# An LSTM over 1024 steps: i's gate moved last and read unsummed, the loops written out, and f and g summed by scans

## The chip, the cores and the metric

The kernel runs on one core of a Trainium2 chip. The metric is device time in microseconds (us) of one execution, less is better; the median of several runs is given.

## What is computed

A residual LSTM layer: x + LSTM(x), with x of (2, 1024, 256), hidden size H = 256, a given first hidden state, fp32 throughout.

```python
xW = jnp.einsum('ntd,dg->ntg', x, Wx) + b        # (2, 1024, 1024)
def step(carry, xw_t):
    prev_h, prev_c = carry
    a = xw_t + prev_h @ Wh
    i, f, o = (jax.nn.sigmoid(a[:, k * H:(k + 1) * H]) for k in range(3))
    g = jnp.tanh(a[:, 3 * H:])
    next_c = f * prev_c + i * g
    next_h = o * jnp.tanh(next_c)
    return (next_h, next_c), next_h
```

Each step needs the h of the step before, so the 1024 steps follow each other.

## The kernel before

Layout: the 256 hidden units lie as M = 2 halves on 128 partitions, with B = 2 batch columns, so a gate is 128 x 4 values (N = 4). Time goes in R = 64 groups of U = 16 steps. Sigmoids are made from tanhs: the weights of f, i and o are halved, and sigmoid = (tanh + 1) / 2.

Precision: the recurrent weights, scaled by a power of two, are split into two fp16 parts (`w_hi`, `w_lo`), and so is h (`h_parts`). A gate is `w_lo` x h's high part + `w_hi` x h's high part + `w_hi` x h's low part, added up in PSUM. x's products are split into three bf16 parts (`xw_sb`), which TensorE adds to PSUM by a multiplication with an identity matrix (a "put").

A step t is the same everywhere (lines as in the profile):

- VectorE `h_high` (L462) makes h's high part from `o_gate` and the tanh of the cell; `h_whole` (L466) makes h in fp32, `h_low` (L472) the rest. `keep_cell` (L476) halves the cell.
- TensorE, `step`: on `h_hi_done` the low weights of f, of g (L219) and half of i's; on `h_lo_done` the high weights of f with both parts of h (L227), the other half of i's low ones, then the high weights of g and i together. g stands twice in its PSUM tile, on both sides of i, so that one addition and one tanh make (g, i, g). Then o (L235). That is 36 matmuls. After them come the puts of the next step's x for f (L197, L200), the input product of a later group (L241, one 128 x 128 block with 32 columns per step, fp32), the puts for g and i (L197, L200) and for o (L211), each when its tile has been read: 7 puts.
- f_ps and gi_ps hold the products with h's two parts side by side; VectorE adds them up with a reduction: `add_f` (L431), `add_gi` (L436).
- ScalarE, in its order: tanh of f (L317), of g, i, g (L319), of o straight from PSUM (L323), and later of the cell (L327). L319 writes where the scan reads.
- VectorE `carry` (L443) makes (tanh f + 1) x half the cell; `new_cell` (L450) is a scan over three pairs per value, which makes tanh(i) x g + g + carry; `open_o` (L454) makes the gate o.
- Besides, VectorE takes the input products out of PSUM (`input_whole`, L383, twice per group) and cuts them into parts (L395 to L412, five instructions per group, each over a whole group), and adds x to h once per group (L480).

Each engine runs its own program, in order, and waits on semaphores. TensorE and VectorE run the first R - AHEAD = 62 groups in a loop of one group per turn and have the rest written out; ScalarE loops over all 64 groups:

```python
            with pe.Fori(0, R - AHEAD) as r:
                for u in range(U):
                    step(r, u, True)
            for t in range((R - AHEAD) * U, T - 1):
                step(t // U, t % U, False)
```

Ahead of the loops, weights are scaled and split (ScalarE, and GpSimd for `w_lo`, L177), and x's first two groups are multiplied. Stores (SyncE) go out in four pieces.

Of the kernel before, what the change touches and what calls it, by code (L numbers as in the profile page):

```python
# [15 lines left out]
U = 16  # L16
AHEAD = 2
# [3 lines left out]
O, F, G, I = range(4)  # L21

G_AGAIN = 4
SLOTS = 5
H_BITS = 14
# [5 lines left out]
def lstm_residual(nc, x_p, h0_p, w_x, w_h, bias, out_p):  # L31
# [11 lines left out]
    with ExitStack() as ctx:  # L43
# [13 lines left out]
        w_lo = sb("w_lo", [P, M, 4 * H], F16)  # L57
        w_scaled = sb("w_scaled", [P, M, 4 * H])
# [6 lines left out]
        xw_sb = sb("xw_sb", [P, R, M, SLOTS, U, X_PARTS, B], BF16)  # L65
        xw_whole = sb("xw_whole", [P, C, U, B])
        xw_left = sb("xw_left", [P, C, U, B])
        ident = sb("ident", [P, P], BF16)
        h0_sb = sb("h0_sb", [P, M, B])
        h_parts = sb("h_parts", [P, M, 2, B], F16)  # L70
        h_ring = sb("h_ring", [P, U, M, B])
        tanh_f = sb("tanh_f", [P, N])
# [9 lines left out]
        gi_bank = bank("gi_ps")  # L82
        o_bank = bank("o_ps")
        f_sum_bank = bank("f_sum_ps")
        gi_sum_bank = bank("gi_sum_ps")
# [5 lines left out]
        f_ps = f_bank[:, 0:M * 2 * B].rearrange("p (m j s b) -> p m j s b", m=M, j=1, s=2)  # L91
        gi_ps = gi_bank[:, 0:M * 3 * 2 * B].rearrange("p (m j s b) -> p m j s b", m=M, j=3, s=2)
        o_ps = o_bank[:, 0:M * B].rearrange("p (m j b) -> p m j b", m=M, j=1)
        f_sum = f_sum_bank[:, 0:N]
        gi_sum = gi_sum_bank[:, 0:N * 3].rearrange("p (m j b) -> p m j b", m=M, j=3)
        scan_out = c_bank[:, 0:N * 3]
        cell = c_bank[:, 2:N * 3:3]
        tanh_c = tanh_c_bank[:, 0:N]
        scan_flat = scan_in[:].rearrange("p n e s -> p (n e s)")
# [3 lines left out]
        scan_gig = scan_in[:].rearrange("p n e s -> p n (e s)")[:, :, 1:4]  # L103
# [16 lines left out]
        w_lo_done = sem("w_lo_done")  # L120
        h0_scaled = sem("h0_scaled")
        cleared = sem("cleared")
        xw_done = sem("xw_done")
        xw_whole_done = sem("xw_whole_done")
        xw_part0_done = sem("xw_part0_done")
        xw_left_done = sem("xw_left_done")
        xw_part1_done = sem("xw_part1_done")
        xw_part2_done = sem("xw_part2_done")
        xw_cut = sem("xw_cut")
        f_done = sem("f_done")  # L130
        gi_done = sem("gi_done")
        o_done = sem("o_done")
        f_sum_done = sem("f_sum_done")
        gi_sum_done = sem("gi_sum_done")
        tanh_f_done = sem("tanh_f_done")
        tanh_gi_done = sem("tanh_gi_done")
        tanh_o_done = sem("tanh_o_done")
        carry_done = sem("carry_done")
        c_done = sem("c_done")
        c_half_done = sem("c_half_done")  # L140
        o_gate_done = sem("o_gate_done")
        tanh_c_done = sem("tanh_c_done")
# [41 lines left out]
        def gate_ps(m, g):  # L184

            if g == F:
                return f_ps[:, m]
            if g == I:
                return gi_ps[:, m, 1:2]
            return gi_ps[:, m, 0:3:2]  # L190

        @block.tensor
        def _(pe):
            def put_parts(ps, slots, r, u, start):

                of = xw_sb[:, r, :, slots, u]
                pe.matmul(ps.rearrange("p m j s b -> p m j (s b)"), ident[:],  # L197
                          of[:, :, :, 0:2].rearrange("p m j s b -> p m j (s b)"),
                          start=start, stop=False, skip_group_check=True)
                return pe.matmul(ps[:, :, :, 0], ident[:], of[:, :, :, 2], start=False, stop=not start,  # L200
                                 skip_group_check=True)

            def put_f(r, u, start):
                return put_parts(f_ps, slice(F, F + 1), r, u, start)

            def put_gi(r, u, start):
                return put_parts(gi_ps, slice(G, G_AGAIN + 1), r, u, start)

            def put_o(r, u, start):
                for part in range(X_PARTS):  # L210
                    mm = pe.matmul(o_ps, ident[:], xw_sb[:, r, :, O:O + 1, u, part], start=(start and part == 0),  # L211
                                   stop=(not start and part == X_PARTS - 1), skip_group_check=True)
                return mm

            def low_weights(g, halves=range(M)):
                for k in halves:
                    for m in range(M):
                        out = gate_ps(m, g)[:, :, 0]
                        pe.matmul(out, w_tile(w_lo, m, g, k), h_parts[:, k, 0:1].to_broadcast(out.shape),  # L219
                                  start=False, stop=False, skip_group_check=True)  # L220

            def high_weights(g):
                for k in range(M):
                    for m in range(M):
                        out = gate_ps(m, g).rearrange("p j s b -> p j (s b)")
                        both = h_parts[:, k].rearrange("p s b -> p (s b)")
                        mm = pe.matmul(out, w_tile(w_hi, m, g, k), both.unsqueeze(1).to_broadcast(out.shape),  # L227
                                       start=False, stop=(k == M - 1), skip_group_check=True)
                return mm

            def o_weights():
                for w, part in ((w_lo, 0), (w_hi, 0), (w_hi, 1)):
                    for k in range(M):
                        for m in range(M):
                            mm = pe.matmul(o_ps[:, m, 0], w_tile(w, m, O, k), h_parts[:, k, part],  # L235
                                           start=False, stop=(part == 1 and k == M - 1), skip_group_check=True)
                return mm
# [6 lines left out]
            def step(r, u, inputs):  # L244

                t = r * U + u
                r_next, u_next = r + (u + 1) // U, (u + 1) % U
                if u == U - 1:
                    pe.wait_ge(xw_cut, r + 2)
                pe.wait_ge(f_sum_done, t + 1)  # L250
                put_f(r_next, u_next, True)
                if inputs:

                    if u == 0:
                        pe.wait_ge(xw_whole_done, M * (r + AHEAD))
                    mm = input_product(u // KD, u % KD, bass.ds((r + AHEAD) * U + LAG, U), U)
                    if u >= U - M:
# [26 lines left out]
            for first, gates in ((F, (F,)), (G, (G, I)), (O, (O,))):  # L284
                for m in range(M):
                    for g in gates:
                        out = o_ps[:, m] if g == O else gate_ps(m, g)[:, :, 0]
                        for k in range(M):
                            pe.matmul(out, w_tile(wh_sb, m, g, k), h0_sb[:, k:k + 1].to_broadcast(out.shape),
                                      start=(m == 0 and g == first and k == 0), stop=False, skip_group_check=True)  # L290
            pe.wait_ge(ident_made, 2)
            pe.wait_ge(xw_cut, 1)
            put_f(0, 0, False).then_inc(f_done, 1)
            put_gi(0, 0, False).then_inc(gi_done, 1)
            put_o(0, 0, False).then_inc(o_done, 1)
            pe.wait_ge(w_lo_done, 1)
            pe.wait_ge(x_rest_in, 16)
            with pe.Fori(0, R - AHEAD) as r:
                for u in range(U):
                    step(r, u, True)  # L300
            for t in range((R - AHEAD) * U, T - 1):
                step(t // U, t % U, False)

        @block.scalar
        def _(act):
# [5 lines left out]

            unscale_reg = act.alloc_register("unscale_reg")
            act.load(unscale_reg, unscale[0:1, 0:1].bitcast(I32))

            def gate_tanhs(t):
                act.wait_ge(f_sum_done, t + 1)
                act.activation(tanh_f[:], f_sum, ACT.Tanh, scale=unscale_reg).then_inc(tanh_f_done, 1)  # L317
                act.wait_ge(gi_sum_done, t + 1)
                act.activation(scan_gig.rearrange("p (m b) e -> p m b e", b=B),  # L319
                               gi_sum.rearrange("p m j b -> p m b j"), ACT.Tanh, scale=unscale_reg)\  # L320
                   .then_inc(tanh_gi_done, 1)
                act.wait_ge(o_done, t + 1)
                act.activation(tanh_o[:], o_ps[:, :, 0], ACT.Tanh, scale=unscale_reg).then_inc(tanh_o_done, 1)  # L323
# [5 lines left out]
            act.wait_ge(cleared, 6)  # L329
            with act.Fori(0, R) as r:  # L330
                for u in range(U):
                    gate_tanhs(r * U + u)
                    cell_tanh(r * U + u)

        @block.vector
        def _(dve):
# [14 lines left out]
            dve.memset(scan_in[:, :, 2, 0], 1.0).then_inc(cleared, 1)  # L351
            dve.wait_ge(w_max_done, 1)
# [64 lines left out]
            for m in range(M):  # L417
                input_whole(first_ps[:, :, 0], m)
# [115 lines left out]
```

## Time and profile before

| | us |
|---|---|
| median of 3 runs (lowest, highest) | 1998.55 (1995.73, 1999.82) |
| the profiled execution | 2002.13 |
| its span, first to last instruction | 2000.3 |
| TensorE busy, matmuls | 1962.6 |
| VectorE busy | 1369.5 |
| ScalarE busy | 617.5 |

How to read it: a matmul's row shows the time from its start to its modelled end, and matmuls overlap, so a busy TensorE is not a full one. The granted TensorE clock is 1.00 throughout, its higher level (2.4 GHz). In rows in order of time, the bracket at the end tells how long the engine had been idle and what released it. The execution that was profiled took 3.6 us more than the median of the runs.

### The profile page before, as it was taken

The numbers are of one execution on the slowest core, as the hardware profiler recorded it, in microseconds if no ns is written. First come the engines' busy times: TensorE is split into PE (matmuls) and PEld (weight loads), VectorE is DVE, ScalarE is ACT, GpSimd is POOL, SyncE is SP. The second block draws the span as 40 slices with busy tenths as digits, with TensorE's granted clock in tenths as the row PEclk, the third lists the DMA queues.
The fourth block names the chain that finished last, engine by engine and source line by source line (L and its number), as shares of the span: only waits on it lengthen the run. The fifth ranks groups of instructions, "written<-read, shape, count | busy, mean of one in ns | idle before, by whom it ended". The sixth has DMA issues, their size and how long they took to land.

```text
span 2000.3 us, 119054 instructions
## 1 busy us (share of the span) xinstructions
PE 1962.6 (98%) x46044; PEld 1854.6 (93%) x46044; DVE 1369.5 (68%) x9747; ACT 617.5 (31%) x4099; POOL 5.1 (0%) x8
## 2 busy tenths in 40 slices
PE   7999999999999999999999999999999999999997
PEld 7999999999999999999999999999999999999986
DVE  5666666666666666666666666666666666666666
ACT  2333333333333333333333333333333333333332
POOL 1000000000000000000000000000000000000000
DMA  2000000000000000000000000000000000000000
GB/s 86 0 0 0 0 0 0 0 0 0 0 0 0 0 0 0 0 0 0 0 21 0 0 0 0 0 0 0 0 0 10 0 0 0 0 0 0 0 10 5
DMA packets 1719, 6.63 MB, mean 3 GB/s; under 512 B 416, under 2 KB 672, under 8 KB 1568
## 3 DMA queue, kind: packets, MB, share of 16 engines
q1 hardware_dynamic: 1696, 6.30, 0.8%
q8 instruction: 17, 0.28, 0.1%
q14 instruction: 6, 0.05, 0.0%
HBM read 4.20 MB, written 2.10 MB: 3 GB/s over the span
## 4 chain that ended last, share of the span: by engine, by line
PE 96%; issue 1%; DVE 1%; ACT 1%; POOLq 0%; DMA 0%; SPq 0%; POOL 0%; DVEq 0%
PE xw_ps L241 24%; PE o_ps L235 16%; PE f_ps L219 13%; PE gi_ps L227 11%; PE gi_ps L219 11%; PE o_ps L211 9%; PE f_ps L227 6%; PE f_ps L200 3%; PE f_ps L197 2%; PE gi_ps L197 1%; PE gi_ps L200 1%; POOLq L43 0%; DMA wh_sb<-w_h 0%; DVE c_ps L450 0%; DVE gi_sum_ps L436 0%
## 5 line engine op out<-in xcount | busy, mean ns | idle before, releaser
L241 PE MATMUL xw_ps<-x_sb,wx_sb 128*128 (+1 forms) x2016 | 618.9, 402 | 11.4 <-DVE wx_sb L338 6.7
L241 PEld LDWEIGHTS xw_ps<-x_sb,wx_sb 128*128 128x128 f32 x2016 | 520.8, 320 | 17.8 <-DVE wx_sb L338 6.7
L317 ACT ACTIVATE tanh_f<-f_sum_ps 128x4 f32<-128x4 f32 x1024 | 177.4, 173 | 1076.6 <-DVE f_sum_ps L431 1076.6
L219 PE MATMUL gi_ps<-h_parts,w_lo 128*128 128x4 f16 x8184 | 469.2, 166 | 0.0
L219 PEld LDWEIGHTS gi_ps<-h_parts,w_lo 128*128 128x128 f16 x8184 | 376.4, 104 | 0.0
L227 PE MATMUL gi_ps<-h_parts,w_hi 128*128 128x8 f16 x8184 | 360.8, 167 | 0.0
L235 PE MATMUL o_ps<-h_parts,w_hi 128*128 128x2 f16 x8184 | 359.8, 165 | 0.0
L211 PE MATMUL o_ps<-xw_sb,ident 128*128 (+1 forms) x3072 | 338.3, 177 | 2.5
L431 DVE TENSOR_REDUCE f_sum_ps<-f_ps 128x4 f32<-128x8 f32 x1024 | 178.6, 174 | 204.2 <-PE f_ps L227 180.6
L227 PEld LDWEIGHTS gi_ps<-h_parts,w_hi 128*128 128x128 f16 x8184 | 297.4, 104 | 0.0
L235 PEld LDWEIGHTS o_ps<-h_parts,w_hi 128*128 128x128 f16 x8184 | 297.4, 104 | 0.0
L197 PEld LDWEIGHTS gi_ps<-xw_sb,ident 128*128 128x128 bf16 x1024 | 292.2, 285 | 0.0
L219 PE MATMUL f_ps<-h_parts,w_lo 128*128 128x2 f16 x4092 | 272.2, 170 | 17.1 <-DVE h_parts L462 9.4
L450 DVE TENSOR_TENSOR_SCAN c_ps<-scan_in 128x12 f32<-128x12 f32 x1024 | 196.3, 192 | 128.0
L211 PEld LDWEIGHTS o_ps<-xw_sb,ident 128*128 128x128 bf16 x3072 | 257.8, 104 | 22.7 <-ACT tanh_o L323 5.2
L219 PEld LDWEIGHTS f_ps<-h_parts,w_lo 128*128 128x128 f16 x4092 | 190.5, 108 | 92.2 <-DVE h_parts L462 12.0
L462 DVE TENSOR_TENSOR h_parts<-o_gate,tanh_c_ps 128x4 f16<-128x4 f32 x1024 | 162.1, 158 | 160.8 <-ACT tanh_c_ps L327 160.8
L436 DVE TENSOR_REDUCE gi_sum_ps<-gi_ps 128x12 f32<-128x24 f32 x1024 | 196.0, 191 | 90.1
L227 PE MATMUL f_ps<-h_parts,w_hi 128*128 128x4 f16 x4092 | 252.0, 166 | 0.0
L235 PE MATMUL o_ps<-h_parts,w_lo 128*128 128x2 f16 x4092 | 250.6, 165 | 0.0
L319 ACT ACTIVATE scan_in<-gi_sum_ps 128x12 f32<-128x12 f32 x1024 | 187.8, 183 | 108.3
L327 ACT ACTIVATE tanh_c_ps<-c_ps 128x4 f32<-128x4 f32 x1024 | 161.8, 158 | 183.8 <-DVE c_ps L450 183.8
(57 smaller groups left out, 2658.4 us busy)
## 6 DMA issues: line engine op xcount, KB each, us to landing
x_sb<-x_p SPq DMA_DIRECT2D x1, 1984.0 KB, 11.1
wx_sb<-w_x SPq DMA_DIRECT2D x1, 1024.0 KB, 4.9
wh_sb<-w_h SPq DMA_DIRECT2D x1, 1024.0 KB, 6.7
out_p<-out_sb SPq DMA_DIRECT2D x1, 1020.0 KB, 4.0
out_p<-out_sb SPq DMA_DIRECT2D x1, 512.0 KB, 2.7
out_p<-out_sb SPq DMA_DIRECT2D x1, 448.0 KB, 2.5
out_p<-out_sb SPq DMA_DIRECT2D x1, 68.0 KB, 1.6
x_sb<-x_p SPq DMA_DIRECT2D x1, 64.0 KB, 4.7
```

Source lines behind the costliest of these rows:

```text
L197: pe.matmul(ps.rearrange("p m j s b -> p m j (s b)"), ident[:], of[:, :, :, 0:2].rearrange("p m j s b -> p m j (s b)"), start=start, stop= ...
L211: mm = pe.matmul(o_ps, ident[:], xw_sb[:, r, :, O:O + 1, u, part], start=(start and part == 0), stop=(not start and part == X_PARTS - 1), ...
L219: pe.matmul(out, w_tile(w_lo, m, g, k), h_parts[:, k, 0:1].to_broadcast(out.shape), start=False, stop=False, skip_group_check=True)
L227: mm = pe.matmul(out, w_tile(w_hi, m, g, k), both.unsqueeze(1).to_broadcast(out.shape), start=False, stop=(k == M - 1), skip_group_check=True)
L235: mm = pe.matmul(o_ps[:, m, 0], w_tile(w, m, O, k), h_parts[:, k, part], start=False, stop=(part == 1 and k == M - 1), skip_group_check=True)
L241: return pe.matmul(xw_ps[:, chunk * n * B:(chunk + 1) * n * B], w_tile(wx_sb, m, g, k), x_sb[:, ts, k, :], start=(k == 0), stop=(k == KD - 1))
L317: act.activation(tanh_f[:], f_sum, ACT.Tanh, scale=unscale_reg).then_inc(tanh_f_done, 1)
L319: act.activation(scan_gig.rearrange("p (m b) e -> p m b e", b=B), gi_sum.rearrange("p m j b -> p m b j"), ACT.Tanh, scale=unscale_reg)\
L431: dve.tensor_reduce(f_sum.rearrange("p (m b) -> p m b", b=B), f_ps[:, :, 0].rearrange("p m s b -> p m b s"), AX.X, ALU.add).then_inc(f_sum ...
L436: dve.tensor_reduce(gi_sum.rearrange("p m j b -> p (m j) b"), gi_ps.rearrange("p m j s b -> p (m j) b s"), AX.X, ALU.add).then_inc(gi_sum_ ...
L450: dve.tensor_tensor_scan(scan_out, scan_by, scan_plus, 0.0, ALU.mult, ALU.add).then_inc(c_done, 1)
L462: dve.tensor_tensor(h_parts[:, :, 0], o_gate[:], tanh_c.rearrange("p (m b) -> p m b", b=B), ALU.mult).then_inc(h_hi_done, 1)
```

## The change

- i gets a PSUM tile of its own, is computed after g, into one set of columns, and ScalarE takes its tanh straight from PSUM (`i_done`); o stands behind it. For this the low part of h meets a third copy of the weights, `w_last` = `w_hi` x 2^-13.
- h's high part is (tanh o + 1) x tanh of the cell, in one scalar_tensor_tensor, with a scale of its own, 2^13 smaller than before; its low part is made with one too.
- f and g keep two sets of product columns and x's parts side by side, three per value, and are summed by a scan with the factors 0, 2^-13 and 1. The tanh of f goes to PSUM; the tanh of g is written twice by a broadcast.
- The cell's scan waits for one semaphore (`cell_in_done`) that counts both its inputs.
- No engine has a loop; all steps are written out.
- x's products are taken out of PSUM by ScalarE (`input_sums`), every second step; VectorE cuts them half a group at a time.

The diff, cut to its core:

```diff
         def step(r, u, inputs):
...
             pe.wait_ge(f_sum_done, t + 1)
-            put_f(r_next, u_next, True)
+            put_beside(f_ps, F, u_next, True)
+            pe.wait_ge(g_sum_done, t + 1)
+            put_beside(g_ps, G, u_next, True)
             if inputs:
...
+                if t == 0:
+                    pe.wait_ge(xw_whole_done, 2 * M * AHEAD)
+                elif k == 0:
+                    pe.wait_ge(xw_read, C * r + chunk)
+                mm = input_product(chunk, k, slice((r + AHEAD) * U + LAG, (r + AHEAD + 1) * U + LAG), U)
...
-            pe.wait_ge(gi_sum_done, t + 1)
-            put_gi(r_next, u_next, True)
+            pe.wait_ge(cell_in_done, 2 * (t + 1))
+            put_one(i_ps, I, u_next, True)
             pe.wait_ge(tanh_o_done, t + 1)
-            put_o(r_next, u_next, True)
+            put_one(o_ps, O, u_next, True)
             pe.wait_ge(h_hi_done, t + 1)
-            low_weights(F)
-            low_weights(G)
-            low_weights(I, range(1))
+            low_weights(f_ps, F)
+            low_weights(g_ps, G)
+            high_part(i_ps, w_hi, I, halves=range(1))
             pe.wait_ge(h_lo_done, t + 1)
-            high_weights(F).then_inc(f_done, 1)
-            low_weights(I, range(1, M))
-            high_weights(G)
-            high_weights(I).then_inc(gi_done, 1)
-            o_weights().then_inc(o_done, 1)
+            both_parts(f_ps, F).then_inc(f_done, 1)
+            both_parts(g_ps, G).then_inc(g_done, 1)
+            high_part(i_ps, w_hi, I, halves=range(1, M))
+            high_part(i_ps, w_lo, I)
+            low_part(i_ps, I).then_inc(i_done, 1)
+            high_part(o_ps, w_hi, O)
+            high_part(o_ps, w_lo, O)
+            low_part(o_ps, O).then_inc(o_done, 1)
...
-            with pe.Fori(0, R - AHEAD) as r:
-                for u in range(U):
-                    step(r, u, True)
-            for t in range((R - AHEAD) * U, T - 1):
-                step(t // U, t % U, False)
+            for t in range(T - 1):
+                step(t // U, t % U, t < (R - AHEAD) * U)
...
         def gate_tanhs(t):
             act.wait_ge(f_sum_done, t + 1)
-            act.activation(tanh_f[:], f_sum, ACT.Tanh, scale=unscale_reg).then_inc(tanh_f_done, 1)
-            act.wait_ge(gi_sum_done, t + 1)
-            act.activation(scan_gig.rearrange("p (m b) e -> p m b e", b=B),
-                           gi_sum.rearrange("p m j b -> p m b j"), ACT.Tanh, scale=unscale_reg)\
-               .then_inc(tanh_gi_done, 1)
+            act.activation(tanh_f, f_sum, ACT.Tanh, scale=unscale_reg).then_inc(tanh_f_done, 1)
+            act.wait_ge(g_sum_done, t + 1)
+            act.activation(scan_g, g_sum.unsqueeze(2).to_broadcast(scan_g.shape), ACT.Tanh, scale=unscale_reg)\
+               .then_inc(tanh_g_done, 1)
+            act.wait_ge(i_done, t + 1)
+            act.activation(scan_i, i_ps.rearrange("p m j b -> p (m j b)"), ACT.Tanh, scale=unscale_reg)\
+               .then_inc(cell_in_done, 1)
             act.wait_ge(o_done, t + 1)
...
+        def input_sums(n):
+            r, chunk = divmod(n, C)
+            act.wait_ge(xw_done, 1 + n + 1)
+            act.activation(xw_whole[:, r + AHEAD, :, chunk], xw_ps[:, chunk * UB:(chunk + 1) * UB]
+                           .rearrange("p (q n) -> p q n", q=2),
+                           ACT.Identity, bias=bias_sb[:, chunk:chunk + 1], scale=scale_a[:, 0:1]).then_inc(xw_read, 1)
...
-        with act.Fori(0, R) as r:
-            for u in range(U):
-                gate_tanhs(r * U + u)
-                cell_tanh(r * U + u)
+        for t in range(T):
+            if t >= KD and t % KD == 0 and t // KD <= C * (R - AHEAD):
+                input_sums(t // KD - 1)
+            gate_tanhs(t)
+            cell_tanh(t)
...
         def add_f(t):
             dve.wait_ge(f_done, t + 1)
-            dve.tensor_reduce(f_sum.rearrange("p (m b) -> p m b", b=B), f_ps[:, :, 0].rearrange("p m s b -> p m b s"),
-                              AX.X, ALU.add).then_inc(f_sum_done, 1)
+            dve.tensor_tensor_scan(f_sums, sum_flat, f_cols, 0.0, ALU.mult, ALU.add).then_inc(f_sum_done, 1)
...
         def h_high(t):
             dve.wait_ge(tanh_c_done, t + 1)
-            dve.wait_ge(o_gate_done, t + 1)
-            dve.tensor_tensor(h_parts[:, :, 0], o_gate[:], tanh_c.rearrange("p (m b) -> p m b", b=B),
-                              ALU.mult).then_inc(h_hi_done, 1)
+            dve.scalar_tensor_tensor(out=h_parts[:, :, 1], in0=tanh_o[:], scalar=1.0,
+                                     in1=tanh_c.rearrange("p (m b) -> p m b", b=B),
+                                     op0=ALU.add, op1=ALU.mult).then_inc(h_hi_done, 1)
...
-            dve.tensor_tensor(h_parts[:, :, 1], h_ring[:, (u + LAG) % U], h_parts[:, :, 0],
-                              ALU.subtract).then_inc(h_lo_done, 1)
+            dve.scalar_tensor_tensor(out=h_parts[:, :, 0], in0=h_parts[:, :, 1], scalar=-H_LOW,
+                                     in1=h_ring[:, (u + LAG) % U], op0=ALU.mult, op1=ALU.add).then_inc(h_lo_done, 1)
...
+        for t in range(T):
+            r, u = divmod(t, U)
+            add_f(t)
+            add_g(t)
+            carry(t)
+            new_cell(t)
+            open_o(t)
+            h_high(t)
+            h_whole(u, t)
+            h_low(u, t)
+            keep_cell(t)
+
+            if u < len(CUTS):
+                CUTS[u](r, 1)
+            if r < R - 1 and HALF <= u < HALF + len(CUTS):
+                CUTS[u - HALF](r + 1, 0)
+            if u == U - 1 - LAG:
+                add_x(r * U, U)
```

`put_beside` is two matmuls with the identity, `put_one` three; `low_weights`, `both_parts` and `low_part` are four matmuls each, `high_part` two per half. That makes 40 matmuls and 10 puts per step.

## Rows read from the trace of the kernel before

**Rows 1.** The page: engines' busy time over the whole span; the chain of waits, by engine.

```profile
PE 1962.6 (98%) x46044; PEld 1854.6 (93%) x46044; DVE 1369.5 (68%) x9747; ACT 617.5 (31%) x4099; POOL 5.1 (0%) x8
...
PE 96%; issue 1%; DVE 1%; ACT 1%; POOLq 0%; DMA 0%; SPq 0%; POOL 0%; DVEq 0%
```

**Rows 2.** One step in order of time: start us, busy us, engine, line, operation.

```profile
1000.72 0.16 DVE L462 TENSOR_TENSOR h_parts<-o_gate,tanh_c_ps 128x4 f16<-128x4 f32 x1 [0.15 <-ACT tanh_c_ps L327]
...
1000.93 0.27 PE L219 MATMUL f_ps<-h_parts,w_lo 128*128 128x2 f16 x4
1000.98 0.16 DVE L472 TENSOR_TENSOR h_parts<-h_ring,h_parts 128x4 f16<-128x4 f32 x1
...
1001.22 0.25 PE L227 MATMUL f_ps<-h_parts,w_hi 128*128 128x4 f16 x4
...
1001.38 0.35 PE L227 MATMUL gi_ps<-h_parts,w_hi 128*128 128x8 f16 x8
1001.51 0.17 DVE L431 TENSOR_REDUCE f_sum_ps<-f_ps 128x4 f32<-128x8 f32 x1 [0.29 <-PE f_ps L227]
...
1001.72 0.17 ACT L317 ACTIVATE tanh_f<-f_sum_ps 128x4 f32<-128x4 f32 x1 [1.03 <-DVE f_sum_ps L431]
1001.77 0.19 DVE L436 TENSOR_REDUCE gi_sum_ps<-gi_ps 128x12 f32<-128x24 f32 x1
...
1001.92 0.17 DVE L443 SCALAR_TENSOR_TENSOR scan_in<-tanh_f,c_half 128x4 f32<-128x4 f32 x1
...
1001.99 0.61 PE L241 MATMUL xw_ps<-x_sb,wx_sb 128*128 x2
1002.00 0.18 ACT L319 ACTIVATE scan_in<-gi_sum_ps 128x12 f32<-128x12 f32 x1
1002.09 0.17 ACT L323 ACTIVATE tanh_o<-o_ps 128x4 f32<-128x4 f32 x1
...
1002.22 0.19 DVE L450 TENSOR_TENSOR_SCAN c_ps<-scan_in 128x12 f32<-128x12 f32 x1
1002.32 0.16 DVE L454 TENSOR_SCALAR o_gate<-tanh_o 128x4 f32<-128x4 f32 x1
1002.42 0.21 PE L197 MATMUL gi_ps<-xw_sb,ident 128*128 x1
...
1002.44 0.16 ACT L327 ACTIVATE tanh_c_ps<-c_ps 128x4 f32<-128x4 f32 x1 [0.18 <-DVE c_ps L450]
...
1002.50 0.34 PE L211 MATMUL o_ps<-xw_sb,ident 128*128 x3
1002.63 0.16 DVE L462 TENSOR_TENSOR h_parts<-o_gate,tanh_c_ps 128x4 f16<-128x4 f32 x1 [0.16 <-ACT tanh_c_ps L327]
```

**Rows 3.** The last 31 steps, without loop and input products, in order of time: `h_high` on VectorE.

```profile
1947.39 0.16 DVE L462 TENSOR_TENSOR h_parts<-o_gate,tanh_c_ps 128x4 f16<-128x4 f32 x1 [0.16 <-ACT tanh_c_ps L327]
...
1949.65 0.16 DVE L462 TENSOR_TENSOR h_parts<-o_gate,tanh_c_ps 128x4 f16<-128x4 f32 x1 [0.50 <-ACT tanh_c_ps L327]
...
1993.94 0.16 DVE L462 TENSOR_TENSOR h_parts<-o_gate,tanh_c_ps 128x4 f16<-128x4 f32 x1 [0.47 <-ACT tanh_c_ps L327]
...
1995.85 0.16 DVE L462 TENSOR_TENSOR h_parts<-o_gate,tanh_c_ps 128x4 f16<-128x4 f32 x1 [0.16 <-ACT tanh_c_ps L327]
```

**Rows 4.** Around a turn of the loop, in order of time: `h_high` on VectorE.

```profile
1010.28 0.16 DVE L462 TENSOR_TENSOR h_parts<-o_gate,tanh_c_ps 128x4 f16<-128x4 f32 x1 [0.16 <-ACT tanh_c_ps L327]
...
1012.24 0.16 DVE L462 TENSOR_TENSOR h_parts<-o_gate,tanh_c_ps 128x4 f16<-128x4 f32 x1 [0.16 <-ACT tanh_c_ps L327]
...
1014.38 0.16 DVE L462 TENSOR_TENSOR h_parts<-o_gate,tanh_c_ps 128x4 f16<-128x4 f32 x1 [0.16 <-ACT tanh_c_ps L327]
```

**Rows 5.** DMA from 1936 to 2000 us, the last 31 steps: queue, kind: packets, MB, share.

```profile
q8 instruction: 11, 0.18, 1.2%
...
q14 instruction: 3, 0.02, 0.1%
```

**Rows 6.** The first step, in order of time, on TensorE.

```profile
24.11 0.19 PE L197 MATMUL f_ps<-xw_sb,ident 128*128 x1 [3.41 <-POOL w_lo L177]
```

More of the change, by code:

```diff
@@ L16 @@
 U = 16
+HALF = U // 2
 AHEAD = 2
@@ L57, in lstm_residual @@
         w_lo = sb("w_lo", [P, M, 4 * H], F16)
+        w_last = sb("w_last", [P, M, 2, H], F16)
         w_scaled = sb("w_scaled", [P, M, 4 * H])
@@ L182, in w_tile, with put_beside @@
             return w[:, k, at:at + P]
[L184 to L190, printed above, removed]
         @block.tensor
         def _(pe):
[L194 to L209, printed above, removed]
+            def put_beside(ps, g, u, start):
+                x = xw_sb[:, :, u // HALF, g, u % HALF]
+                pe.matmul(ps[:, :, 1:3], ident[:], x[:, :, 0:2], start=start, stop=False, skip_group_check=True)
+                return pe.matmul(ps[:, :, 2], ident[:], x[:, :, 2], start=False, stop=not start, skip_group_check=True)
@@ L210, in put_o, with put_one, low_weights @@
+            def put_one(ps, g, u, start):
                 for part in range(X_PARTS):
-                    mm = pe.matmul(o_ps, ident[:], xw_sb[:, r, :, O:O + 1, u, part], start=(start and part == 0),
+                    mm = pe.matmul(ps, ident[:], xw_sb[:, :, u // HALF, g:g + 1, u % HALF, part], start=(start and part == 0),
                                    stop=(not start and part == X_PARTS - 1), skip_group_check=True)
                 return mm
-            def low_weights(g, halves=range(M)):
+            def low_weights(ps, g):
+                for k in range(M):
+                    for m in range(M):
+                        pe.matmul(ps[:, m, 1], w_tile(w_lo, m, g, k), h_parts[:, k, 1],
+                                  start=False, stop=False, skip_group_check=True)
@@ L216, in low_weights, with both_parts, high_part @@
+            def both_parts(ps, g):
+                for k in range(M):
+                    for m in range(M):
+                        mm = pe.matmul(ps[:, m, 0:2], w_tile(w_hi, m, g, k), h_parts[:, k],
+                                       start=False, stop=(k == M - 1), skip_group_check=True)
+                return mm
+            def high_part(ps, w, g, halves=range(M)):
                 for k in halves:
                     for m in range(M):
-                        out = gate_ps(m, g)[:, :, 0]
@@ L219, in low_weights, with low_part @@
[L219 removed]
+                        pe.matmul(ps[:, m, 0], w_tile(w, m, g, k), h_parts[:, k, 1],
                                   start=False, stop=False, skip_group_check=True)
[L222 removed]
+            def low_part(ps, g):
                 for k in range(M):
                     for m in range(M):
[L225 to L227 removed]
+                        mm = pe.matmul(ps[:, m, 0], w_last[:, k, [O, I].index(g), m * P:(m + 1) * P], h_parts[:, k, 0],
@@ L228, in high_weights @@
                                        start=False, stop=(k == M - 1), skip_group_check=True)
[L229 to L236, printed above, removed]
@@ L414, in _ @@
-            CUTS = [cut_part0, cut_left, cut_part1, cut_part2, g_again]
+                for q in range(2):
+                    dve.scalar_tensor_tensor(out=xw_whole[:, r, q, half],
+                                             in0=ps[:, half, q * HALF * B:(q + 1) * HALF * B], scalar=scale_a[:, 0:1],
+                                             in1=bias_sb[:, half].unsqueeze(2).to_broadcast([P, 4, HALF * B]),
+                                             op0=ALU.mult, op1=ALU.add).then_inc(xw_whole_done, 1)
@@ L478, in add_x @@
             def add_x(at, n):
-                out, x = (a[:, bass.ds(at, n)].rearrange("p t m b -> p (t m b)") for a in (out_sb, x_sb))
+                out, x = (a[:, at:at + n].rearrange("p t m b -> p (t m b)") for a in (out_sb, x_sb))
                 dve.scalar_tensor_tensor(out=out, in0=h_ring[:, 0:n].rearrange("p u m b -> p (u m b)"),
-                                         scalar=2.0 ** -H_BITS, in1=x, op0=ALU.mult, op1=ALU.add)\
+                                         scalar=0.5 / H_LOW, in1=x, op0=ALU.mult, op1=ALU.add)\
                    .then_inc(out_done, 1)
-            def group(r, cut_next, inputs):
-                for u in range(U):
-                    t = r * U + u
-                    add_f(t)
-                    add_gi(t)
-                    carry(t)
-                    new_cell(t)
-                    open_o(t)
-                    h_high(t)
-                    h_whole(u)
-                    h_low(u, t)
-                    keep_cell(t)
-                    if inputs and u >= U - M:
-                        m = u - (U - M)
-                        dve.wait_ge(xw_done, M * r + m + 2)
-                        input_whole(group_ps, m)
-                    if cut_next and u % 2 and u // 2 < len(CUTS):
-                        CUTS[u // 2](r + 1)
-                    if u == U - 1 - LAG:
-                        add_x(r * U, U)
-            with dve.Fori(0, R - AHEAD) as r:
-                group(r, True, True)
-            group(R - 2, True, False)
-            group(R - 1, False, False)
+            for t in range(T):
[15 more added lines that the diff above has]
+                    add_x(r * U, U)
             add_x(T, LAG)
```

176 lines of the change are left out of this document (92 added, 84 removed).

## The prediction

> **What bounds the kernel now.** I read the page first: TensorE is busy for 98% of the span, and the chain of waits puts 96% on it [rows 1]. That invites the reading "TensorE has too much to do". The order of time inside one step tells otherwise [rows 2]. The reader should follow one step from `h_high` (L462, 1000.72) to the next (1002.63): 1.91 us, in seven handoffs. `h_high` to the first recurrent matmul 0.21; ten matmuls with the high part of h 0.29, to 1001.22; fourteen more, the last one's own 0.17 and the handoff to VectorE, which adds up g and i (L436, 1001.77), 0.55; to the tanh of g and i (L319) 0.23; to the scan that makes the cell (L450) 0.22; to its tanh (L327) 0.22; to `h_high` 0.19. These make the 1.91. Matmuls follow each other every 0.027 us (six between 1001.22 and 1001.38), however many columns they have, while each one is shown as busy for 0.17; so overlapped records fill TensorE's row even where it could take more. The proof is at the end of the program, where steps have no input product: there, too, one step takes 1995.85 - 1993.94 = 1.91 us [rows 3]. The period is a ring of latencies; TensorE's input products and the puts of the next step's x lie beside it.
>
> Two things come on top. At each turn of the loop two steps are long: 1.96 and 2.14 instead of 1.91 [rows 4], 0.28 us, times R - AHEAD = 62 turns, 17 us. And in the last 31 steps, written out without a loop, VectorE twice waited 0.50 and 0.47 us ahead of `h_high` where 0.16 is normal [rows 2, 3], while instruction packets arrived [rows 5].
>
> **The ring after the change**, counted from `h_high` = 0, with the present place in brackets.
> - `h_high` becomes a scalar_tensor_tensor. Nearest rows: L443 of that kind 0.17, L472 a tensor_tensor 0.16, so +0.00 to +0.01; I take +0.004. It no longer waits for `o_gate`, which was ready early anyway: nothing.
> - The ten matmuls ahead of the wait for h's low part stay ten. `h_low` becomes a scalar_tensor_tensor too: L472 began at 0.26, took 0.16, and its matmul began at 0.50, with hardly 0.02 to spare, so at most 0.01 is lost; I take 0.
> - Four f matmuls, then f's sum at 0.79 (0.79). It is a scan of 12 values instead of a reduction of 8. The only scan on record, L450 over 12 values, takes 0.19; the reductions take 0.17 (8 values) and 0.19 (24). I take 0.19; bounds 0.16 (cheapest VectorE row, L454) and 0.25 (0.19 and a third more, since a scan that reads PSUM is not on record).
> - tanh of f at 0.79 + 0.19 + 0.04 (handoff of L431 to L317) = 1.02. It now writes PSUM as L327 does: 0.16 instead of 0.17. `carry` at 1.02 + 0.16 + 0.03 = 1.21, ready for the scan at 1.21 + 0.17 + 0.03 = 1.41.
> - g's four matmuls follow f's at once, so g is summed at 0.79 + 4 x 0.027 = 0.90 (g and i together: 1.05); VectorE can start then, as L454 starts 0.10 behind L450. tanh of g at 0.90 + 0.19 + 0.04 = 1.13.
> - i has no sum: 10 further matmuls, ready for ScalarE at 0.90 + 0.27 = 1.17. ScalarE starts the next instruction 0.09 behind the last (L319, L323), so i's tanh starts at 1.13 + 0.09 = 1.22. **This queue, not i's matmuls, is late last.** 1.22 + 0.17 + 0.03 = 1.42, and the ways of f (1.41) and i (1.42) meet within 0.01.
> - The scan thus starts at 1.43 (1.50) with the longer `h_high` in, the cell's tanh at 1.65, the next `h_high` at 1.84 to 1.85.
> - o's 12 matmuls end the stream: its tanh at 1.17 + 0.32 = 1.49, before the cell's at 1.65; `open_o` at 1.49 + 0.17 + 0.03 = 1.69, and `h_high` could follow at 1.79. 0.06 of slack.
>
> **TensorE** gets 40 recurrent matmuls per step for 36 and 10 puts for 7. Its own ring: 0.21 + 0.29 + 30 x 0.027 = 1.31; four puts 0.11, 1.42; the input product, from 0.04 later until the next put can start (1001.99 to 1002.42), 0.47, 1.89; six puts 0.16, 2.05. The next step's matmuls want to start at 1.85 + 0.21 = 2.06. So TensorE fits with 0.01 to spare: the slack that it had is spent. I take 1.85 for the step, gain 0.062, times 1023 steps: **-63 us**. Bounds: 1.82 (sums as cheap as 0.16) and 1.91 (sums of 0.25, or puts that don't stream).
>
> **Hidden work.** The split of the inputs moves to ScalarE (`input_sums`, every second step of the first 62 groups): it stands ahead of the tanh of f, where ScalarE is idle for 1.03 us (L317), and an instruction there takes 0.16 to 0.18; if that cover went, it would cost some 0.2 us in 496 steps. VectorE loses two additions per group, and its cuts are halved and put behind `keep_cell`, where it idles for 0.29 ahead of f's sum (L431); today's cuts of twice the size lie there too. At the start, `w_last` costs ScalarE two copies, and TensorE waits for `w_lo` from GpSimd for 3.41 us anyway [rows 6]. Stores are untouched.
>
> **Loops and code.** The loops' 17 us go: **-17 us**. In return all code is read once, as in the last 31 steps. The two stalls there cost 0.50 - 0.16 = 0.34 and 0.31 and lie 44.3 us, 23 steps, apart [rows 3], with 9.5 working instructions a step [rows 1] and, by the code, two that only wait (ahead of L450 and L462): some 11. The change leaves 9.6, so one stall per 27 steps, 38 in all; ScalarE, now also without a loop, issues some 5.2, so some 20 more. Three small-queue packets against two stalls [rows 5] leave room for twice as many. Bounds: none exposed, 0, and 120 x 0.34 = 41 us. With the ways of f, g and i so close, few places of the step hide 0.34; I take three quarters of 58: **+15 us**. So the end of the loops by itself is worth about nothing.
> The trace thus shows that a turn of the loop costs 0.28, and that a step of straight code costs 0.3 more where code arrives at a bad place. The Trainium skill (Runtime: NRT & Kernel Launch, Instruction fetch mechanics) says that crossing from one block of code into the next is mostly hidden, and that it is taken branches which can stall the fetching, a reason to write loops out. By that rule the turns' 17 us are gained in full and the +15 is 0. No run so far shows such a crossing that is hidden for sure; the two that can be seen were not.
>
> **Sum.** The profiled execution took 2002.1 us for its span of 2000.3: 2002.1 - 63 - 17 + 15 = 1937. The median of the runs, 1998.55, lies 3.6 below that execution: 1933.5, said as 1934.
>
> **Rivals.**
> 1. *Code is free* (the rule above): ring as forecast, no exposed stall, 1934 - 15 = 1919. For it: no visible stall of TensorE's packets. Against: both stalls [rows 3]. Chance 0.17.
> 2. *A new bound eats the step's gain*: TensorE, with 0.01 to spare, has puts that come every 0.033 instead of 0.027 (ten of them: +0.06; L211's three take 0.34 together in the loop), or a PSUM scan takes 0.25. Step 1.90: 1023 x 0.05 = 51 us back, 1985. For it: TensorE's slack. Against: in straight code nothing on TensorE has to compute addresses. Chance 0.17.
> 3. *TensorE starves for code*, slower than before. In the last 31 steps, 43 matmuls each (36 + 7), its queue took 11 packets [rows 5], 121 matmuls a packet; 1023 steps of 52 need 440. If each held the ring up as VectorE's did, 440 x 0.34 = 150 us: 2084. It turns slower from (63 + 17 - 15) / 440 = 0.15 us a packet. For it: the loop brought none of these packets and TensorE has lost its slack. Against: with 11 packets in 31 steps only two steps were long, and both waits stand on VectorE. Chance 0.07.
> 4. *The change doesn't do what it says*: ScalarE's tanh of o stands ahead of the cell's tanh. If o were ready 0.15 later than reckoned, the ring would go by o, and i's early start would be worth nothing: step 1.91, about 1996. Chance 0.04.
>
> **Numbers.** Forecast 0.55, rivals 0.17, 0.17, 0.07, 0.04. The range goes from rival 1 with a step of 1.83 (1919 - 20 = 1899, said as 1900) to a little beyond rival 2 (1988); it leaves out rivals 3 and 4, 0.11, and some 0.08 at the ends of the others. Under 0.2%, 4 us, can't be told from no change. Faster 0.88; slower 0.09 (rival 3, and the worst of rivals 2 and 4); same 0.03.
>
> **What would show it.** `h_high` to `h_high` 1.85 in undisturbed steps; f's sum at 0.79, g's at 0.90, tanh of i at 1.22 right behind g's, the cell's scan at 1.43; sums of 0.19; no long step at multiples of 16; stalls of 0.3 in front of VectorE or ScalarE instructions, some 60 to 120, none on TensorE. Wrong: a matmul stream that reaches the wait for `h_high` late, i's tanh waiting for matmuls instead of g, sums over 0.22, or a period that hangs on input products (steps with them longer than the last 31).

## The result and the profile after

The changed kernel takes 1887.68 us (median of 4 runs, 1887.01 to 1887.72) where the kernel before takes 1997.24 (4 runs): a ratio of 0.9449, interval 0.9433 to 0.9466. The forecast was 1934, in a range from 1900 to 1988.

The page, engines' busy time and the queues that bring code, answers to [rows 1, 5]:

```profile
PE 1869.9 (99%) x53210; PEld 1864.4 (99%) x53210; DVE 1377.7 (73%) x9822; ACT 863.8 (46%) x5621; POOL 5.8 (0%) x8
...
q8 instruction: 416, 6.82, 1.5%
...
q14 instruction: 121, 0.99, 0.2%
```

TensorE is at 99% (98% before), with 7166 more matmuls in 115 us less. All code is now fetched once: 416 and 121 packets. One step in order of time (start us, busy us, engine, line) answers to [rows 2]:

```profile
1001.20 0.16 DVE L491 SCALAR_TENSOR_TENSOR h_parts<-tanh_o,tanh_c_ps 128x4 f16<-128x4 f32 x1
...
1001.70 0.25 PE L221 MATMUL f_ps<-h_parts,w_hi 128*128 128x4 f16 x4
...
1001.98 0.19 DVE L466 TENSOR_TENSOR_SCAN f_sum_ps<-sum_by,f_ps 128x12 f32<-128x12 f32 x1 [0.15 <-PE f_ps L221]
...
1002.07 0.24 PE L234 MATMUL i_ps<-h_parts,w_last 128*128 128x2 f16 x4
1002.09 0.18 DVE L470 TENSOR_TENSOR_SCAN tanh_c_ps<-sum_by,g_ps 128x12 f32<-128x12 f32 x1
...
1002.20 0.16 ACT L330 ACTIVATE f_sum_ps<-f_sum_ps 128x4 f32<-128x4 f32 x1 [1.04 <-DVE f_sum_ps L466]
...
1002.31 0.18 ACT L332 ACTIVATE scan_in<-tanh_c_ps 128x8 f32<-128x8 f32 x1
...
1002.38 0.17 ACT L335 ACTIVATE scan_in<-i_ps 128x4 f32<-128x4 f32 x1
...
1002.39 0.24 PE L234 MATMUL o_ps<-h_parts,w_last 128*128 128x2 f16 x4
1002.39 0.17 DVE L475 SCALAR_TENSOR_TENSOR scan_in<-f_sum_ps,c_half 128x4 f32<-128x4 f32 x1
...
1002.59 0.19 DVE L482 TENSOR_TENSOR_SCAN c_ps<-scan_in 128x12 f32<-128x12 f32 x1
...
1002.67 0.17 ACT L338 ACTIVATE tanh_o<-o_ps 128x4 f32<-128x4 f32 x1
1002.82 0.16 ACT L343 ACTIVATE tanh_c_ps<-c_ps 128x4 f32<-128x4 f32 x1
...
1002.88 0.17 DVE L486 TENSOR_SCALAR o_gate<-tanh_o 128x4 f32<-128x4 f32 x1
1003.01 0.16 DVE L491 SCALAR_TENSOR_TENSOR h_parts<-tanh_o,tanh_c_ps 128x4 f16<-128x4 f32 x1
...
1003.08 0.16 DVE L497 TENSOR_TENSOR h_ring<-o_gate,tanh_c_ps 128x4 f32<-128x4 f32 x1
...
1003.14 0.22 PE L208 MATMUL o_ps<-xw_sb,ident 128*128 128x4 bf16 x3
...
1003.23 0.27 PE L215 MATMUL f_ps<-h_parts,w_lo 128*128 128x2 f16 x4
...
1003.28 0.16 DVE L503 SCALAR_TENSOR_TENSOR h_parts<-h_parts,h_ring 128x4 f16<-128x4 f16 x1
```

`h_high` (L491) comes 1.81 after the last one. Counted from that: f's sum (L466) 0.78, g's (L470) 0.89, tanh of f 1.00, of g 1.11, of i (L335) 1.18, `carry` (L475) 1.19, the cell's scan 1.39, its tanh 1.62; over many steps the medians lie 0.01 later. Steps take 1.818 on average, with the input product or, in the last 31, without. Below, a step is called long when it exceeds the usual one of its kernel by more than 0.04. Beyond the first, no step of the changed kernel is long: neither turns [rows 4] nor stalls [rows 3] are left.

Of the 115 us by which the span is shorter, the step gives (1.912 - 1.818) x 1023 = 96, the turns and stalls of before 18, the start 1.

### The profile page after: what moved, and what is told of

The parts are those of the page before. It is cut to its first block, busy times and chain, and to the rows that moved or that the text cites. A ratio compares the mean times of both kernels' runs of the same rounds, so it can differ in the third digit from the quotient of the medians.

```text
span 1885.2 us, 122051 instructions
## 1 busy us (share of the span) xinstructions
PE 1869.9 (99%) x53210; PEld 1864.4 (99%) x53210; DVE 1377.7 (73%) x9822; ACT 863.8 (46%) x5621; POOL 5.8 (0%) x8
## 4 chain that ended last, share of the span: by engine, by line
PE 98%; DVE 1%; issue 0%; DMA 0%; ACT 0%; POOLq 0%; SPq 0%; POOL 0%; DVEq 0%
PE xw_ps L240 25%; PE o_ps L228 12%; PE i_ps L228 11%; PE f_ps L215 7%; PE f_ps L221 6%; PE o_ps L234 6%; PE g_ps L221 6%; PE i_ps L234 6%; PE g_ps L215 6%; PE o_ps L208 4%; PE i_ps L208 3%; PE f_ps L203 2%; PE g_ps L203 2%; PE f_ps L204 1%; PE g_ps L204 1%
## 5 line engine op out<-in xcount | busy, mean ns | idle before, releaser
L240 PE MATMUL xw_ps<-x_sb,wx_sb 128*128 128x32 f32 (+1 forms) x2016 | 616.6, 401 | 6.6 <-DVE wx_sb L364 6.6
L228 PE MATMUL i_ps<-h_parts,w_hi 128*128 128x2 f16 x4092 | 392.2, 165 | 0.0
L208 PEld LDWEIGHTS i_ps<-xw_sb,ident 128*128 128x128 bf16 x3072 | 372.9, 174 | 0.0
L466 DVE TENSOR_TENSOR_SCAN f_sum_ps<-sum_by,f_ps 128x12 f32<-128x12 f32 x1024 | 190.7, 186 | 209.9 <-PE f_ps L221 182.2
L228 PEld LDWEIGHTS i_ps<-h_parts,w_hi 128*128 128x128 f16 x4092 | 267.3, 104 | 0.0
L475 DVE SCALAR_TENSOR_TENSOR scan_in<-f_sum_ps,c_half 128x4 f32<-128x4 f32 x1024 | 169.8, 166 | 120.3 <-ACT f_sum_ps L330 0.2
L221 PE MATMUL g_ps<-h_parts,w_hi 128*128 128x4 f16 x4092 | 253.4, 168 | 0.0
L208 PE MATMUL i_ps<-xw_sb,ident 128*128 128x4 bf16 x3072 | 251.7, 175 | 0.0
L215 PE MATMUL g_ps<-h_parts,w_lo 128*128 128x2 f16 x4092 | 251.7, 166 | 0.0
L228 PE MATMUL i_ps<-h_parts,w_lo 128*128 128x2 f16 x4092 | 250.7, 165 | 0.0
L234 PE MATMUL o_ps<-h_parts,w_last 128*128 128x2 f16 x4092 | 250.7, 165 | 0.0
L234 PE MATMUL i_ps<-h_parts,w_last 128*128 128x2 f16 x4092 | 250.7, 165 | 0.0
```

Source lines behind the costliest of these rows:

```text
L208: mm = pe.matmul(ps, ident[:], xw_sb[:, :, u // HALF, g:g + 1, u % HALF, part], start=(start and part == 0), stop=(not start and part == X ...
L215: pe.matmul(ps[:, m, 1], w_tile(w_lo, m, g, k), h_parts[:, k, 1], start=False, stop=False, skip_group_check=True)
L221: mm = pe.matmul(ps[:, m, 0:2], w_tile(w_hi, m, g, k), h_parts[:, k], start=False, stop=(k == M - 1), skip_group_check=True)
L228: pe.matmul(ps[:, m, 0], w_tile(w, m, g, k), h_parts[:, k, 1], start=False, stop=False, skip_group_check=True)
L234: mm = pe.matmul(ps[:, m, 0], w_last[:, k, [O, I].index(g), m * P:(m + 1) * P], h_parts[:, k, 0], start=False, stop=(k == M - 1), skip_gro ...
L240: return pe.matmul(xw_ps[:, chunk * n * B:(chunk + 1) * n * B], w_tile(wx_sb, m, g, k), x_sb[:, ts, k, :], start=(k == 0), stop=(k == KD - 1))
```

## Experiments

Each ratio is against the kernel before, run in turn on the same chip. That one took 2000 to 2003 us there, and the changed kernel 1890.67:

> The changed kernel itself, unaltered, beside the three others: 1888 if this chip's before takes 1997, 1890 to 1894 if it takes 2001 to 2003, as in the batches of the other experiments.

Measured: 0.9439 (0.9426 to 0.9452), 1.820 per step, as expected. The other variants of the changed kernel are read against 1890.7; some 3 us of such a difference can come from the batch, as the kernel before differed by that much between batches.

**What the loops and the code cost.** TensorE's steps alone written out, in the kernel before:

```diff
-            with pe.Fori(0, R - AHEAD) as r:
-                for u in range(U):
-                    step(r, u, True)
-            for t in range((R - AHEAD) * U, T - 1):
-                step(t // U, t % U, False)
+            for t in range(T - 1):
+                step(t // U, t % U, t < (R - AHEAD) * U)
```

> The kernel before with TensorE's steps written out, VectorE and ScalarE looping as before. Theory A (code in straight line is free, and most of a turn's 0.27 us is VectorE's own branch and registers): the long steps at the turns stay at 0.2 us or more each, the time falls by under 5 us, to some 1993. Theory B (a turn costs because TensorE's branch stalls it): the long steps vanish, 62 x 0.27 = 17 us less, 1981. Theory C (code arriving for TensorE holds the step up, 0.15 us or more for each of some 370 packets): slower, over 2035.

Measured: 1989.06, ratio 0.9929 (0.9915 to 0.9942), 14 us less: theory B for the greater part. Of the 0.28 per turn, 0.05 is left. So TensorE's turn was most of it. Beside the turns, the only long steps are the two of the last 31 [rows 3], so TensorE's code packets, 360 of them, cost nothing that a step shows.

All engines written out (VectorE's and ScalarE's loops replaced by Python's `for` likewise):

> The kernel before with no loop on any engine and nothing else changed. Theory A (code is free where an engine never loops; the two stalls of 0.3 us in the last 31 steps come from having left a loop): no step longer than 1.95 us, 17 us less, 1981. Theory B (my prediction: a stall of 0.3 us at some 45 to 90 places of VectorE's straight code and 20 to 40 of ScalarE's): steps of 2.2 us some 45 times or more, the gain of 17 us is given back, 1990 to 2000.

Measured: 1994.2, ratio 0.9955 (0.9941 to 0.9969). 43 steps are long, by 0.05 to 0.37 and by 8.8 us together. So theory B, my prediction's, holds in kind and in the time, but only about half of the 17 us is given back, and the instructions that start late are all VectorE's, none ScalarE's. Beside `h_high` they are, among others, `h_whole` and `open_o`; the waits for which no other releaser was found, in total, times, longest:

```profile
DVE h_ring L462 <- issue: 1.5, 8, 0.2
DVE o_gate L450 <- issue: 1.4, 8, 0.2
```

What the changed kernel lacks beside loops are instructions of VectorE that only wait: in these kernels an instruction carries one wait, and a second one stands in the trace as a record of its own, as ahead of L450 and L462 in the kernel before. So the written-out kernel once more, with two semaphores shared:

```diff
-                dve.wait_ge(tanh_gi_done, t + 1)
-                dve.wait_ge(carry_done, t + 1)
+                dve.wait_ge(cell_in_done, 2 * (t + 1))
...
-                dve.wait_ge(tanh_c_done, t + 1)
-                dve.wait_ge(o_gate_done, t + 1)
+                dve.wait_ge(h_in_done, 2 * (t + 1))
...
```

> The kernel before with no loop, as in the second experiment (1994, 43 long steps, 8.8 us), and with each instruction of VectorE waiting for one semaphore: both inputs of the cell's scan count up one, the cell's tanh and the gate o another. So VectorE has no instruction that only waits. Theory A (code arriving holds VectorE up only where its sequencer stands at an instruction that only waits, since else it has handed the next instructions on): no long step, 9 us less than the second experiment against the same before, a ratio of 0.991. Theory B (the stalls belong to straight code of this length or to ScalarE): 40 or more long steps remain, ratio 0.9955.

Measured: 1985.51, ratio 0.9914 (0.99 to 0.9927), and no long step: theory A in what it forecast. The waits for the cell's tanh ahead of `h_high`, in total, times, longest; first the written-out kernel, then the one with shared semaphores:

```profile
DVE h_parts L458 <- ACT tanh_c_ps L324: 162.8, 1016, 0.5
```

```profile
DVE h_parts L457 <- ACT tanh_c_ps L325: 160.6, 1024, 0.2
```

The longest falls from 0.5 to 0.2, which is the normal one. And the reverse, one wait more in the changed kernel:

```diff
         def h_high(t):
+            dve.wait_ge(tanh_o_done, t + 1)
             dve.wait_ge(tanh_c_done, t + 1)
```

> The changed kernel with one more wait ahead of h_high, for the tanh of o, which open_o has already waited for: an instruction that only waits and never comes last. Theory A (it makes VectorE's sequencer stand until the tanh of o is there, and code that arrives then comes late): the usual step as now, 1.82, and 20 to 80 long steps, 5 to 20 us more than the changed kernel. Theory B (a wait that is over costs nothing): no long step, the changed kernel's time within 3.

Measured: 1964.82, ratio 0.9809 (0.9794 to 0.9824). 23 long steps besides the first, 6.5 us together, as theory A says; but the usual step grew too, to 1.887, which neither had. The reason is in the trace: of the two waits it is the one for the cell's tanh that got an instruction of its own, and that one does come last.

In order of time, the cell's tanh and `h_high`; then waits of `h_high`, `h_whole` and `h_low` that no other engine ended:

```profile
1002.81 0.16 ACT L343 ACTIVATE tanh_c_ps<-c_ps 128x4 f32<-128x4 f32 x1
...
1003.07 0.16 DVE L492 SCALAR_TENSOR_TENSOR h_parts<-tanh_o,tanh_c_ps 128x4 f16<-128x4 f32 x1
```

```profile
DVE h_parts L492 <- issue: 3.1, 8, 0.4
...
DVE h_ring L498 <- issue: 1.9, 8, 0.2
...
DVE h_parts L504 <- DVE h_ring L498: 1.4, 7, 0.2
```

From tanh to `h_high` 0.26 instead of 0.19 (1002.82 to 1003.01 above): an instruction that only waits costs 0.07 where it ends last. The long delays stand in the three VectorE instructions behind it (8, 8 and 7 of them), and nowhere else.

The trace also says which 23 steps. By count, a packet on the small code queue (q14) holds 128 instructions: VectorE and ScalarE have 15458 records in the changed kernel, and 121 packets arrive. Counted in VectorE's records, every instruction that starts late in this run lies a multiple of 128 behind the first one that does, at a crossing from one stretch of 128 into the next. Here 23 of the 85 crossings fall on `h_high`, `h_whole` or `h_low`, and exactly these make their steps long, by some 0.35, 0.32 and 0.16; in the changed kernel, too, 23 crossings fall on these three, and none is seen. In the kernel written out without shared semaphores, 43 of 92 crossings fall on the scan, `open_o`, the second waiting instruction, `h_high`, `h_whole` or `h_low`, and these are its 43 long steps. None of these delays had a small-queue packet under way: the last had landed 1.6 us or more before the late instruction started, the next one started behind it. So what shows is the crossing, where an instruction that only waits lies just ahead of it, and not code that is still arriving, as theory A puts it.

**The high part of h.** Made from o's gate again, with the scale moved to the whole h:

```diff
-            dve.scalar_tensor_tensor(out=h_parts[:, :, 1], in0=tanh_o[:], scalar=1.0, in1=tanh_c..., op0=ALU.add, op1=ALU.mult)
+            dve.wait_ge(o_gate_done, t + 1)
+            dve.tensor_tensor(h_parts[:, :, 1], o_gate[:], tanh_c..., ALU.mult)
...
```

> The changed kernel with the high part of h made from the gate o again (tensor_tensor of o_gate and the cell's tanh, waiting for both), the scale moved to the whole h. My prediction's term (making h_high from both tanhs is worth nothing, since o_gate is ready early anyway): 1888 within 8. Theory B (o now comes so late that its gate ends 0.04 us behind the cell's tanh, at 1.69 + 0.17 + 0.03 = 1.89 against 1.81 for h_high): every step 0.07 to 0.08 longer, 1960 to 1970.

Measured: 2039.77, ratio 1.0181 (1.0165 to 1.0196), slower than the kernel before: 1.960 per step, 0.14 more where theory B allows half of that, and 23 long steps besides the first. The second wait is in it, so once more with one shared semaphore:

> The third experiment (high part of h from the gate o, 1.960 per step, 24 long steps) with one shared semaphore in place of two waits. Theory A (0.07 of its 0.14 is the gate's lateness, 0.066 the start behind an instruction that only waits): 1.89 per step, no long steps, 1960 to 1966. Theory B (the gate's lateness costs all of it): 1.96, 2030 or more.

Measured: 1960.9, ratio 0.9793 (0.9778 to 0.9808), 1.887 per step, no long step but the first. Theory A: 0.07 is the gate, 0.07 the instruction that only waits. Without the one-instruction `h_high`, o's place at the end would have cost 70 us of the gain.

**i.** Summed by a third scan, as f and g are (i gets the functions that f and g use, `put_beside`, `low_weights` and `both_parts`, and an `add_i` behind `add_g`):

> The changed kernel with i's products in three columns per value and summed by a third scan, as f and g are: 8 recurrent matmuls and 2 puts for i instead of 12 and 3. Theory A (leaving out i's sum shortens the ring): i's matmuls are ready 0.107 earlier, at 1.06, the third scan and its handoff take 0.22, i's tanh starts at 1.28 instead of 1.19, the step is 1.90, 1970 to 1980. Theory B (TensorE's stream is the bound, and five matmuls less give back what the sum costs): under 1888, or 1888 within 10.

Measured: 1972.52, ratio 0.9859 (0.9844 to 0.9874), 1.900 per step: theory A. In order of time, the sums of g and i, their tanhs and the cell's scan:

```profile
1001.93 0.19 DVE L472 TENSOR_TENSOR_SCAN tanh_c_ps<-sum_by,g_ps 128x12 f32<-128x12 f32 x1
...
1002.09 0.19 DVE L476 TENSOR_TENSOR_SCAN c_ps<-sum_by,i_ps 128x12 f32<-128x12 f32 x1
...
1002.15 0.18 ACT L334 ACTIVATE scan_in<-tanh_c_ps 128x8 f32<-128x8 f32 x1
...
1002.31 0.18 ACT L337 ACTIVATE scan_in<-c_ps 128x4 f32<-128x4 f32 x1
...
1002.52 0.19 DVE L488 TENSOR_TENSOR_SCAN c_ps<-scan_in 128x12 f32<-128x12 f32 x1
```

i's tanh comes 0.16 behind g's instead of 0.07, waiting for the sum that starts 0.16 behind g's. Reading i unsummed is worth 82 us, though it costs TensorE five matmuls. Then i's last four matmuls behind o's first four:

> The changed kernel with o's first four matmuls ahead of i's last four, so that i is ready 0.107 us later and o no later than now. Theory A (i's tanh waits for g's tanh on ScalarE's queue, with 0.03 of slack against its matmuls): the step grows by 0.107 - 0.03 = 0.08, to 1.90, 1966. Theory B (i's matmuls have 0.1 or more to spare, as f's way sets the step): 1888 within 5. Theory C (i's matmuls already set the step): +0.107, 1997.

Measured: 1965.18, ratio 0.9823 (0.9808 to 0.9838), 1.894 per step: theory A. In order of time, i's last matmuls, the tanhs of g and i:

```profile
1001.84 0.24 PE L234 MATMUL i_ps<-h_parts,w_last 128*128 128x2 f16 x4
...
1001.98 0.18 ACT L332 ACTIVATE scan_in<-tanh_c_ps 128x8 f32<-128x8 f32 x1
...
1002.12 0.18 ACT L335 ACTIVATE scan_in<-i_ps 128x4 f32<-128x4 f32 x1
```

Now i's tanh follows its matmuls, which end at 2.08, by 0.04. They end 0.107 later than in the changed kernel, and the step grew by 0.074; so i's matmuls had 0.03 to spare.

**Sums.** Reductions for scans (the factor 2^-13 left out):

```diff
-            dve.tensor_tensor_scan(f_sums, sum_flat, f_cols, 0.0, ALU.mult, ALU.add)
+            dve.tensor_reduce(f_sum, f_cols.rearrange("p (n s) -> p n s", s=X_PARTS), AX.X, ALU.add)
...
```

> The changed kernel with f and g summed by a reduction over the three columns in place of the scan. It leaves out the factor 2^-13 on the low part's column. Theory A (a scan of 12 costs 0.186 and a reduction about 0.178, and both f's and g's ways set the step): 0.008 less per step, 1880. Theory B (the sums are not what the step hangs on, or cost the same): 1888 within 3. Theory C (a reduction is the dearest operation of VectorE): some 0.02 more per step, over 1900.

Measured: 1890.09, ratio 0.9436 (0.9423 to 0.9449), 1.820 per step: theory B, no difference. The reductions do take 0.179 and the scans 0.186; but `h_whole` (L497) starts 0.081 behind `h_high` instead of 0.076, and h's low part and f's sum, which follow from it, come 0.008 later. `h_whole` waits for o's gate, which in the changed kernel ends at 1003.05, 0.03 ahead of it (1003.08). So as soon as the ways of f and g get shorter, o's way, through its gate and `h_whole` to `h_low`, sets the step.

**TensorE's slack.** Two more matmuls behind the puts for o:

> The changed kernel with two more matmuls per step on TensorE, which add zeros to o's tile behind the puts for o. Theory A (TensorE's own stream fills the step with 0.01 to spare): the step grows by 2 x 0.027 - 0.01 = 0.04 in the 992 steps with input products and not at all in the last 31; 1925 to 1940. Theory B (the ring of latencies alone sets the step, and TensorE has 0.06 or more to spare): 1888 within 5.

Measured: 1910.11, ratio 0.955 (0.9535 to 0.9564); 1.841 per step, in the last 31 1.820. In order of time, `h_high` and the first matmuls that use it:

```profile
1002.76 0.16 DVE L495 SCALAR_TENSOR_TENSOR h_parts<-tanh_o,tanh_c_ps 128x4 f16<-128x4 f32 x1
...
1003.02 0.25 PE L216 MATMUL f_ps<-h_parts,w_lo 128*128 128x2 f16 x4
```

They start 0.26 behind `h_high` instead of 0.22 (1003.01 to 1003.23): now TensorE comes late. Two matmuls of 0.027 cost 0.021, so 0.03 was to spare, not 0.01: theory A in kind, with a time below its range.

**ScalarE's spacing.** The tanh of g with an address of one dimension more:

> The changed kernel with the tanh of g addressed as (halves, batch, copy) instead of (values, copy); the same 8 results. In the kernel before, ScalarE started 0.094 us behind an instruction of that shape, in the changed one 0.073 behind g's. Theory A (the added dimension is what cost the 0.02): i's tanh at 0.094 behind g's, the step longer by 0.02, 1908. Theory B (it has to do with something else, the next instruction or how long i's data were ready): 0.073 stays, 1888 within 3.

Measured: 1890.33, ratio 0.9448 (0.9435 to 0.9461), 0.074 between the two tanhs: theory B. What I took for ScalarE's pace was something else, and the trace of before says what; TensorE's last matmuls for o there:

```profile
1001.70 0.35 PE L235 MATMUL o_ps<-h_parts,w_hi 128*128 128x2 f16 x8
```

They end at 1002.05, and 0.04 later, at 1002.09, the tanh of o begins [rows 2]: it waited for its matmuls, not for the instruction ahead of it.

## Why the prediction was wrong

The median missed by 46 us. The sum had 1937 for a profiled execution, and 1887.0 was measured: 33 of these 50 lie in the step (96 us gained, 63 forecast), 15 in the code, 2 in the turns and the start. 4 come back in the medians: the sum took off 3.6, as the profiled execution of the kernel before lay above its median, while the changed kernel's median lies 0.7 above its own. The direction was right, and so were the places of f, g and i in the ring.

- *"Loops and code", -17 and +15.* The turns' 17 us are real: 18 in the experiment with shared semaphores. The +15 failed. I took two stalls of the last 31 steps for a property of straight code, and missed that the change takes away what exposes them: by its one semaphore for the scan and its `h_high` without the gate, VectorE has no instruction left that only waits. Nor did the two stalls come while packets arrived, as the prediction had it: the next small-queue packet started 0.7 us behind each late `h_high`. In the kernel before, written out, straight code did cost 8.8 us, all on VectorE; of the 20 stalls forecast for ScalarE none came. Rival 1 was right about the time of this part. The Trainium skill (Runtime: NRT & Kernel Launch, Instruction fetch mechanics) calls the cost of crossing from one block of code into the next mostly hidden. That holds in the changed kernel, 537 packets without a long step beyond the first, and fails for 43 of VectorE's 92 crossings in the kernel before, written out; what decides here is the instruction that only waits. Why, was not measured. A guess that would fit: VectorE has its next instructions handed on by the time it crosses, except just behind an instruction that only waits. The Trainium skill (Advanced Engine Details and Errata, Engine Queue Depths) gives ScalarE and VectorE queues of 8; no run here shows that depth.
- *"ScalarE starts the next instruction 0.09 behind the last".* Mis-sized: 0.07. I read L319 and L323 as a queue without asking when o's data were ready. Tanh of i at 1.18 to 1.19 instead of 1.22.
- *The step of 1.85.* f's sum at 0.79 and g's at 0.90 came as forecast (0.78 to 0.79, 0.89 to 0.90), and a sum took 0.186. The ways of f and i still meet, at 1.39 to 1.40 instead of 1.42, mostly for i's 0.03: about half of the 33 us. The other half is rounding. The prediction's own terms, 1.42 + 0.004 + 0.22 + 0.19, make 1.834, and it took 1.85. The bound of 1.82 was named, but for sums of 0.16, which did not come; and the range stopped at 1.83, too short for a sum of seven handoffs rounded to 0.01, over 1023 steps.
- *"`h_high` no longer waits for `o_gate`: nothing".* Wrong as a price: 70 us. The gate was early before; o at the end of the stream makes it late (1.69 + 0.17 + 0.03 = 1.89, by numbers that the prediction has). The sum didn't suffer, as the change has both halves.
- *o: "0.06 of slack".* That counted o's way to `h_high` alone. o's gate also feeds `h_whole`, and there it has next to none, as the reductions show: `h_whole` starts where the gate's end allows it. Rival 4 still did not come about, since o was ready as early as reckoned (its tanh at 1.47 to 1.48, 1.49 forecast).
- *TensorE "with 0.01 to spare".* 0.03; rival 2 did not come about, and rival 3 neither: 360 packets in the first experiment and 416 in the changed kernel lengthen no step.
- *ScalarE's order behind g, not i's matmuls, is late last.* Right: i's matmuls have 0.03 of slack, and leaving out i's sum is worth 82 us.

## What to carry to other kernels

In a ring of latencies (each handoff waits for the one before), look for when the data were ready before an interval between two instructions is taken for the engine's own pace. Give each instruction on the critical engine one wait, by letting several producers count up one semaphore: here it saved 0.07 us a step where the second wait ends last, and it kept the crossings between stretches of code off the path. When a producer is moved back, reprice every consumer with its new time, also those that were early.

## What was not expected of the hardware

An instruction of VectorE that only waits delays the next one by 0.07 us when it ends last. Where VectorE's code crosses into its next 128 instructions just behind such a one, the step is longer by up to 0.37 us, though no packet of the small code queue is under way. In the kernels that had none in their written-out code, no step but the first was long.
